# Mixed attention: causal selects on GpSimd in place of score masks on TensorE, and the last values moved behind the next scores

**Profile.** How to read it: one execution, slowest core, us unless ns; L and a number is a source line. 1 busy time by engine, 2 the same in 40 slices (tenths; PEclk the granted TensorE clock), 3 DMA queues, 4 the chain that set the end, 5 groups by cost and what they waited for, 6 DMA issues and landing times. The chain is left out here.

```text
span 3654.9 us, 60043 instructions
## 1 busy us (share of the span) xinstructions
PE 3152.3 (86%) x19490; PEld 1768.0 (48%) x19490; DVE 2270.8 (62%) x4579; ACT 1492.7 (41%) x1853; POOL 270.1 (7%) x282
## 2 busy tenths in 40 slices
PE   6979999999968896999999999989999999964398
PEld 5745555555546664444444444444444444443287
DVE  6655555555534444767777767777776767636444
ACT  2312333232312221456555656565564656530132
POOL 0001111111110000000000000000000000003323
PEclk8989999999989997779989979998897979876599
DMA  6854444444449998333233233223323233022143
GB/s 227 305 147 121 122 123 127 128 122 123 107 161 302 305 304 233 72 72 79 58 67 81 61 61 81 63 60 81 67 55 69 61 73 80 3 84 76 34 127 58
DMA packets 293119, 418.64 MB, mean 115 GB/s; under 512 B 53293, under 2 KB 176523, under 8 KB 288688
## 3 DMA queue, kind: packets, MB, share of 16 engines
q1 hardware_dynamic: 279152, 387.48, 40.2%
q0 software_dynamic: 13760, 28.36, 2.7%
HBM read 254.69 MB, written 164.86 MB: 115 GB/s over the span
## 5 line engine op out<-in xcount | busy, mean ns | idle before, releaser
L1210 ACT ACTIVATE d_prob<-d_pS 128x1024 f32<-128x1024 f32 (+4 forms) x1088 | 984.5, 948 | 797.6 <-PE d_pS L1328 481.0
L1144 DVE TENSOR_REDUCE d_part<-d_pM 128x1 f32<-128x512 f32 x1536 | 960.5, 683 | 227.4 <-PE d_pM L1260 225.9
L1260 PE MATMUL d_pM<-d_kc,d_qc 48*128 48x512 f32 x1536 | 543.1, 464 | 98.7 <-DVE d_part L1144 84.2
L1294 PE MATMUL d_pY<-d_prob,d_v 128*32 128x512 f32 (+4 forms) x4352 | 585.7, 618 | 0.5 <-ACT d_prob L1210 0.5
L589 DVE TENSOR_REDUCE b_negm<-b_pM 128x1 f32<-128x128 f32 (+3 forms) x512 | 247.5, 484 | 338.8 <-PE b_pM L651 338.2
L1328 PE MATMUL d_pS<-d_qc,d_kc 49*128 49x512 f32 (+1 forms) x1664 | 418.1, 482 | 2.3 <-ACT d_prob L1210 2.3
L625 ACT ACTIVATE b_prob<-b_pS 128x1024 f32<-128x1024 f32 (+3 forms) x256 | 180.1, 703 | 579.2 <-PE b_pS L671 579.2
L1260 PEld LDWEIGHTS d_pM<-d_kc,d_qc 48*128 48x128 f32 x1536 | 244.0, 207 | 283.3 <-DVE d_part L1144 233.5
L1328 PEld LDWEIGHTS d_pS<-d_qc,d_kc 49*128 49x128 f32 (+1 forms) x1664 | 172.3, 197 | 375.8 <-ACT d_prob L1210 265.1
L649 PE MATMUL b_pM<-b_k,b_q 128*128 128x128 f32 (+3 forms) x512 | 207.1, 406 | 50.0 <-DMA b_v<-lat_v 48.9
L598 DVE RECIPROCAL b_rec<-b_y 128x128 f32<-128x128 f32 x256 | 238.7, 935 | 14.6 <-ACT b_y L620 14.6
(11 more groups left out here) (247 smaller groups left out, 4419.8 us busy)
## 6 DMA issues: line engine op xcount, KB each, us to landing
b_q<-q0h SPq DMA_DIRECT2D x128, 256.0 KB, 4.3
d_v<-v SPq DMA_DIRECT2D x32, 1024.0 KB
d_kc<-c1h SPq DMA_DIRECT2D x128, 200.2 KB, 6.8
v<-c_vx SPq DMA_DIRECT2D x32, 768.0 KB
q0h<-a_qh SPq DMA_DIRECT2D x16, 1024.0 KB, 4.6
q0l<-a_ql SPq DMA_DIRECT2D x16, 1024.0 KB, 7.5
b_q<-q0l SPq DMA_DIRECT2D x64, 256.0 KB, 4.0
b_k<-lat_h SPq DMA_DIRECT2D x64, 256.0 KB, 4.6
```

The source lines that it names most:

```text
L1144: nc.vector.tensor_reduce(part[k][:, c, n:n + 1], pM[:, slot, :], AX.X, ALU.max, negate=True).then_inc(job_read, 1)
L1210: nc.scalar.activation(prob[0:n, prob_slot(k, c), 2 * j:2 * j + 2, lo:S], pS[0:n, j, :, lo:S], ACT.Exp, scale=HW ** -0.5).then_inc(exp_don ...
L1260: nc.tensor.matmul(pM[:, slot, :], qc[k][half(a, PARTS), j, t * P:(t + 1) * P], kc[k][half(a, PARTS), j, n * S:(n + 1) * S], start=True, s ...
L1294: last = nc.tensor.matmul(pY[32 * h:32 * h + 32, lo:S], v[k][0:n, c, 32 * h:32 * h + 32], prob[0:n, prob_slot(k, c), h, lo:S], start=j == ...
```

**Old kernel.**

- median of 3 runs: 3695.38 us (3627.7 to 3708.17)
- profiled execution: 3656.59 us, span 3654.9 us
- mean granted TensorE clock: 0.904
- TensorE matmul (PE): 3152.3 us, 86% of the span, 19490 instructions
- VectorE (DVE): 2270.8 us, 62%
- ScalarE (ACT): 1492.7 us, 41%
- GpSimd (POOL): 270.1 us, 7%, 282 instructions

**Computes.**

```python
x = x + _L0_attn_ref(_layernorm(x), ...)          # latent attention
x = x + _L0_xattn_ref(_layernorm(x), ctx_512, ...) # mixed attention: self plus cross
x = x + _L0_ffn_ref(_layernorm(x), ...)            # routed experts
...
def _L0_xattn_ref(x, cross_input, Wk, bk, Wq, bq, Wv, bv, Wck, bck, Wcq, bcq, Wcv, bcv, Wp, bp):
    ...
    scale = np.float32(1.0 / np.sqrt(D))
    ...
    att = jnp.einsum('bhqd,bhkd->bhqk', q, k) * scale
    causal = jnp.tril(jnp.ones((T, T), bool))
    att = jnp.where(causal[None, None], att, -jnp.inf)
    y = jnp.einsum('bhqk,bhkd->bhqd', jax.nn.softmax(att, axis=-1), v)
    ...
    attc = jnp.einsum('bhqd,bhkd->bhqk', qc, kc) * scale
    y = y + jnp.einsum('bhqk,bhkd->bhqd', jax.nn.softmax(attc, axis=-1), vc)
    y = y.transpose(0, 2, 1, 3).reshape(x.shape[0], T, C)
    return y @ Wp + bp
```

**Modification.**

1. The transposed scores of the self chunks lose their mask matmuls. Instead, after each of the two exponentials of a self chunk, GpSimd sets the entries of the diagonal block above the causal line to zero in `prob` (`affine_select`, 128 x 2 x 128), and the value matmuls of self chunks wait for these selects (`cut_done`) and not for the exponentials.
2. The masks of the maxima become one matmul over the full array (128 rows of contraction) in place of two over half of it. The half-array constants and the twelve small transfers that built them go.
3. The value matmuls of a step's last chunk are issued after the first scores of the next step (and after the jobs that stand there), no longer before them.
4. GpSimd's store of a step's result is issued one step later, behind the selects. The counters named `passed` of several stages become one shared semaphore.

```diff
@@ -214,12 +213,6 @@
...
             sp.dma_start(g["slot_rows"].rearrange("(p n) c -> p n c", p=P), empty[:, :, :]).then_inc(g["empty_out"], 16)
-            sp.wait_ge(const_set, 9)
-            for a in range(2):
-                for s in range(2):
-                    for whole, halves in (("identb", "id_half"), ("mask_t", "mask_t_half"), ("mask_n", "mask_n_half")):
-                        sp.dma_start(g[halves][a * 64:(a + 1) * 64, s, :], g[whole][s * 64:(s + 1) * 64, :]).then_inc(half_in, 16)
-            sp.wait_ge(half_in, 16 * 12)
             sp.wait_ge(in_x, 16 * 15)
...
@@ -1111,11 +1116,22 @@
...
 
-            def body(it, k, follow):
+            def store(it, k):
                 pool.wait_ge(z_part, 2 * it + 2)
...
 
+            def body(it, k, follow):
+                for c in range(TT):
+                    for j in range(2):
+                        wait_apart(pool, passed, exp_done, (it * CH + c) * 2 + j + 1)
+                        diagonal = prob[:, prob_slot(k, c), 2 * j:2 * j + 2, P * c:P * (c + 1)]
+                        nc.gpsimd.affine_select(out=diagonal, in_=diagonal, compare_op=ALU.is_ge, fill=0.0, base=0,
+                                                pattern=[[0, 2], [1, P]], channel_multiplier=-1).then_inc(cut_done, 1)
+                if not is_first(it):
+                    store(it - 1, (k - 1) % K)
+
             steps(pool, body)
+            store(STEPS - 1, (STEPS - 1) % K)
             for k in range(K):
...
@@ -1239,20 +1245,15 @@
...
                     diagonal = pM[:, slot, 0:2 * w].rearrange("p (j n) -> p j n", j=2)[:, :, P * t:w]
-                    for s in range(2):
-                        last = nc.tensor.matmul(diagonal, g["id_half"][half(a, 64), s, :],
-                                                g["mask_n_half"][half(a, 64), s, :].unsqueeze(1).broadcast_to([64, 2, P]),
-                                                start=False, stop=s == 1, skip_group_check=True)
-                    last.then_inc(job_done, 1)
+                    nc.tensor.matmul(diagonal, g["identb"][:, :], g["mask_n"][:, :].unsqueeze(1).broadcast_to([P, 2, P]),
+                                     start=False, stop=True, skip_group_check=True).then_inc(job_done, 1)
                 elif kind == "self":
...
                                      start=True, stop=False)
-                    for s in range(2):
-                        last = nc.tensor.matmul(pM[:, slot, P * t:w], g["id_half"][half(a, 64), s, :], g["mask_n_half"][half(a, 64), s, :],
-                                                start=False, stop=s == 1)
-                    last.then_inc(job_done, 1)
+                    nc.tensor.matmul(pM[:, slot, P * t:w], g["identb"][:, :], g["mask_n"][:, :],
+                                     start=False, stop=True).then_inc(job_done, 1)
                 elif kind == "cross":
...
@@ -1289,7 +1290,10 @@
...
                     at_least(pe, y_ready, 2 * it + cross)
-                pe.wait_ge(exp_done, (it * CH + c) * 2 + 2)
+                if cross:
+                    pe.wait_ge(exp_done, (it * CH + c) * 2 + 2)
+                else:
+                    pe.wait_ge(cut_done, (it * TT + c) * 2 + 2)
                 for h in range(4):
...
@@ -1326,21 +1330,18 @@
...
                             last = nc.tensor.matmul(pS[0:n, j, a, lo:S], keys[k][half(a, PARTS + 1), j, b * P:b * P + n],
-                                                    qry[k][half(a, PARTS + 1), j, lo:S], start=True, stop=bool(cross))
-                        if not cross:
-                            for s in range(2):
-                                for a in range(2):
-                                    last = nc.tensor.matmul(pS[:, j, a, lo:lo + P], g["id_half"][half(a, 64), s, :],
-                                                            g["mask_t_half"][half(a, 64), s, :], start=False, stop=s == 1)
+                                                    qry[k][half(a, PARTS + 1), j, lo:S], start=True, stop=True)
                         last.then_inc(st_done, 1)
...
                         values(it, k, c - 1)
-                values(it, k, CH - 1)
+                    elif not is_first(it):
+                        values(it - 1, (k - 1) % K, CH - 1)
                 assert made >= len(jobs)
...
             steps(pe, body)
+            values(STEPS - 1, (STEPS - 1) % K, CH - 1)
             n = len(step_jobs(False, True))
```

More of the change, by code:

```diff
@@ L190, in prepare @@
             "wqT_tr", "wqT_done", "up_tr", "up_done", "rw_tr", "rw_done"))
-        half_in = r.sem("half_in")
         wt_mm, wt_done, wvo_mm, wvo_done = (r.sem(n) for n in ("wt_mm", "wt_done", "wvo_mm", "wvo_done"))
@@ L355, in latent_stage @@
         lat_done, v_done, q_done, high, low, v_ready = (r.sem(n) for n in ("a_lat_done", "a_v_done", "a_q_done", "a_high", "a_low", "a_v_ready"))
-        lat_out, passed = r.sem("a_lat_out"), r.sem("a_passed")
+        lat_out, passed = r.sem("a_lat_out"), g["passed"]
         q_out = [r.sem(f"a_q_out_{half}") for half in range(2)]
@@ L734, in cross_stage @@
         job_done, high, low, vals, ctr = (r.sem(n) for n in ("c_job_done", "c_high", "c_low", "c_vals", "c_ctr"))
-        keys_out, cvals_out, vals_out, passed = (r.sem(n) for n in ("c_keys_out", "c_cvals_out", "c_vals_out", "c_passed"))
+        keys_out, cvals_out, vals_out = (r.sem(n) for n in ("c_keys_out", "c_cvals_out", "c_vals_out"))
+        passed = g["passed"]
         splits_out = [r.sem(f"c_splits_out_{t}") for t in range(3)]
@@ L999, in mixed_attention @@
         job_done, job_read, comb, ks_set, kc_set = (r.sem(n) for n in ("d_job_done", "d_job_read", "d_comb", "d_ks_set", "d_kc_set"))
-        st_done, exp_done, pv_done, y_ready, rec_done, mean_done, z_part = (r.sem(n) for n in (
-            "d_st_done", "d_exp_done", "d_pv_done", "d_y_ready", "d_rec_done", "d_mean_done", "d_z_part"))
+        st_done, exp_done, cut_done, pv_done, y_ready, rec_done, z_part = (r.sem(n) for n in (
+            "d_st_done", "d_exp_done", "d_cut_done", "d_pv_done", "d_y_ready", "d_rec_done", "d_z_part"))
+        passed = g["passed"]
         block = ctx.enter_context(nc.Block())
@@ L1043, in before, with chunk, prob_slot @@
             return n + jobs_before - max(m for m in range(jobs_before) if m % RING == n)
+        def chunk(c):
+            if c < TT:
+                return 0, c, c * P, P
+            return 1, c - TT, 0, P if c < CH - 1 else LAST
+        def prob_slot(k, c):
+            return (k * CH + c) % K
         def steps(engine, body):
@@ L1186, in _ @@
             read_sums(STEPS - 1, (STEPS - 1) % K, 1, first_job(STEPS - 1) + n, n % RING)
[L1188 to L1196, removed]
         @block.scalar
@@ L1383, in route_stage @@
             "e_sent", "e_stored"))
-        zt_done, zT_ready, passed = r.sem("e_zt_done"), r.sem("e_zT_ready"), r.sem("e_passed")
+        zt_done, zT_ready, passed = r.sem("e_zt_done"), r.sem("e_zT_ready"), g["passed"]
         block = ctx.enter_context(nc.Block())
@@ L1628, in expert_stage @@
         tr_done, h_done, o_done, y_ready, added = (r.sem(n) for n in ("f_tr_done", "f_h_done", "f_o_done", "f_y_ready", "f_added"))
-        passed = r.sem("f_passed")
+        passed = g["passed"]
         block = ctx.enter_context(nc.Block())
@@ L1794, in decoder_layer @@
             "mask_t": r.sb("mask_t", [P, P], BF16), "mask_n": r.sb("mask_n", [P, P], BF16),
-            "id_half": r.sb("id_half", [P, 2, P], BF16), "mask_t_half": r.sb("mask_t_half", [P, 2, P], BF16),
-            "mask_n_half": r.sb("mask_n_half", [P, 2, P], BF16),
             "before": r.sb("before", [P, P], BF16), "onesb": r.sb("onesb", [P, P], BF16), "ones": r.sb("ones", [P, P], F32),
@@ L1802, in decoder_layer @@
             "x_res": r.sb("x_res", [P, B * TT * D], F32),
+            "passed": r.sem("passed"),
         }
```

**Estimate beforehand.** TensorE's queue was taken to set the pace in mixed attention's self chunks (15.06 of 16 us busy). 3695 - 56 - 16 = 3623 us, put at 3615 us for stretches at a lower clock; range 3550 to 3680 us.

**Effect.** Run time went up by 6.0%.

The changed kernel took 3854.06 us (median of 4 runs, 3835.44 to 3873.36) against 3661.54 us of the kernel before, timed beside it (4 runs, 3621.61 to 3708.17). The ratio is 1.0596, 95% interval 1.0483 to 1.071: slower. The prediction was 3615 us. Ratios here compare only the faster runs of each kernel, so they differ a little from the quotient of the medians.

A forecast was written before the change was run, and what follows sets the result against it.

The forecast's parts named there:

- the part that the prediction credited with nothing: Maxima's masks, two half-array passes to one full-array pass: no gain credited, since halves of neighbouring jobs may have overlapped already.
- some 8 us more of gain: Stretches at a lower clock make each removed matmul dearer, so the forecast went from 3623 to 3615 us.
- The 56 us of the score masks: Mask matmuls on transposed scores removed: 0.22 us per group of four, eight groups a step, 32 steps, 56 us gained.
- The 16 us of the moved values: A step's last value matmuls, moved behind the next step's first scores, shorten later waits: 0.5 us a step, 16 us gained.
- The way to end slower that was named: Slow selects and semaphore hops stall TensorE about 1 us per self chunk: 128 us, 3751 us; slower by over 2%, chance 0.07.
- the 0.57 us estimated: Eight GpSimd selects a step, each estimated at up to 0.57 us; 1.65 us of slack holds the second select.

**Why the prediction was wrong.**

The prediction had 3615 us, 2% under the 3695 us that it started from; the change made the kernel 6% slower, 3854.06 us against 3661.54 of the kernel before beside it.

**The main cause is the part that the prediction credited with nothing.** The masks of the maxima went from two half-array matmuls to one on the full array. The prediction saw that halves of neighbouring jobs may overlap (a job is the scores of one block for the maxima, with its mask), and drew from it only that nothing is gained. The runs show what is lost: with this part alone the kernel before went to a ratio of 1.0822 (1.0688 to 1.0956), and with this part alone undone the changed kernel came back to 1.0072 (1.0011 to 1.0133). The scores around a mask use one half of the array each, and with half-array masks the two halves run side by side. A full-array mask starts only when the scores ahead are all but done: at full clock nearly all of them begin their weight load 0.07 us before the modelled end of these scores. That load waited 344 ns on average, against 35 ns for a half (226 against 32 ns at full clock alone), and two jobs that held the queue for 0.41 us hold it for 1.06. The Trainium skill says in "TensorE: Matmul & The Clock Gate", Part 3, that a weight load overlaps with running matmuls only where they use other row groups; these waits agree.

It is the alternation that costs most, and not the full array. With the same full-array masks issued after the scores of two jobs and not of one, a second mask in a row waited 0 ns, the mean wait fell to 130 ns, the step at full clock from 52.5 to 51.1 us (50.2 before), and the kernel took 3688.93 us beside 3689.11 of the kernel before. Nor is it the number of passes: with one half-array pass per maximum in place of two, the step at full clock took 49.8 us, and the kernel 3688.6 us.

**The loss has two parts, and the larger is the clock.** The prediction read a clock of 1.00 from one window and priced its terms at it; from the low clock it expected only some 8 us more of gain. At full clock a step, one of 32 of the mixed attention, went from 50.2 to 51.5 us; over 31 steps that is 40 of the 214 us that the steps grew by. The other 174 us were lost at the low clock: the stage spent about 806 us at half clock, against 341. These are worked out from the mean clock of the stage, 0.79 and 0.90, and 174 us for 465 more at the low level is 0.37 us lost per microsecond, near the 0.44 of the kernel before, whose steps took 55.08 us on average ((55.08 - 50.2) x 31 = 151 us for 341). That the alternation brings the falls is shown by their number and place. Sixteen of the 26 falls after the change, and ten of 21 with the full-array masks alone, come 3 to 7 us into the self chunks of a step, where masks and scores alternate, with TensorE idle for no more than 0.32 us at a stretch in the 8 us ahead. Of such falls the kernel before has none among 12, the paired masks none among 9, the single half-array passes none among 24, and the changed kernel with its half-array masks back one among 18. Why the clock falls in such a stretch stays open; the other falls, as the 24 with fewer passes, come elsewhere.

**The 56 us of the score masks didn't come.** The prediction took 0.22 us a group of masks from the distance of two starts and multiplied by 256. With that part alone a step at full clock is 0.4 us shorter and not 1.75. From the third chunk's first scores to the transposes behind them, the distance went in one step of each kernel only from 0.45 to 0.32 us: the transposes use the full array and started 0.07 us before the modelled end of what stood ahead, first the masks and now the scores. So this group gave 0.13 us and not 0.22. Eight times that is still more than 0.4; what took up the rest, VectorE's reading of the maxima for one, no run separates. The 12 us that were left (0.4 x 31) went to the clock, 409 us at the low level in place of 341, and the time was the same: ratio 1.0005 (0.9948 to 1.0063).

**The 16 us of the moved values had the wrong sign.** The prediction had sixteen value matmuls, 1.93 us, move behind the next step's first scores; only eight of them were the last chunk's and moved. ScalarE's wait for the first scores did shrink, from 2.14 to 1.14 us. But the copy of the sums in ScalarE's queue then waited for the moved values, 41.4 us over the stage against 3.8, and with this part alone a step at full clock took 50.8 us, 0.6 longer, and the kernel a ratio of 1.012 (1.0002 to 1.0237).

**The way to end slower that was named didn't happen.** It had the values of self chunks waiting for the selects, 128 us in all. A select took 405 ns, within the 0.57 us estimated, and over the stage TensorE waited less than 1 us for selects; in one step read in full the values started 2.75 us after the select they need.

**What to carry to other kernels.**

In this kernel matmuls on halves of the array ran beside each other only as long as no matmul of the full array stood between them: before a half-array helper is merged into "one full pass", count the change-overs in TensorE's order, and if full-array passes are wanted, issue them together. A matmul's worth is what the next start moves by and not its own distance to the next one: look which engine or drain sets the pace once it is gone. Where the granted clock moves between two levels, price a change on the whole stage's mean clock: here 40 us lost at the full clock came with 174 us lost at the low one.

**What the runs showed of the hardware.**

TensorE counted as busy for 7.82 of 8 us at the full clock, and in the next 8 us the granted clock was 0.55, with TensorE busy for all 8. The low clock lasted 31 us per fall after the change, about 30 before it, and 18 with single half-array masks. In each kernel TensorE waited 2.2 to 3.3 us at the beginning of every third step, eight times in the stage, and with the paired masks seven of the nine falls came within about 2 us of such a wait. On GpSimd a select of 128x256 float32 took 405 ns, less than twice the 286 ns of 128x128:

```profile
L1128 POOL TENSOR_SCALAR_AFFINE_SELECT d_prob<-d_prob 128x256 f32<-128x256 f32 x256 | 103.7, 405 | 1846.8 <-ACT d_prob L1216 1846.8
```
